# Mask product behind the scores on half the keys, router logits at the unit's beginning, three shared banks dealt out anew

**Profile.** The page is one execution under the profiler, slowest core; times in us unless marked ns, Lnnn a source line. Parts: engine busy times, 40 slices in busy tenths (PEclk is TensorE's granted clock), DMA queues, the critical chain, the costliest instruction groups (busy, mean ns, idle before and its releaser), DMA issues.

```text
span 1419.9 us, 33139 instructions
## 1 busy us (share of the span) xinstructions
PE 1330.2 (94%) x8742; PEld 1042.5 (73%) x8742; DVE 979.4 (69%) x4500; ACT 1058.3 (75%) x2886; POOL 608.1 (43%) x663
## 2 busy tenths in 40 slices
PE   3899999999999999999966799999999999999997
PEld 1456666656666666566555699999999999988886
DVE  3458888888888888888784555555555555547877
ACT  3799999999999999999865266666666666653332
POOL 1002444444444444444452456666666666640000
PEclk9899999999999999999988899999999999999999
DMA  7233354453543544534438555555555555438876
GB/s 237 87 108 121 140 179 138 156 180 120 175 163 133 177 142 154 178 123 159 154 103 262 194 170 169 173 173 173 173 172 171 173 169 169 129 128 305 292 273 203
DMA packets 142820, 241.28 MB, mean 170 GB/s; under 512 B 21035, under 2 KB 106925, under 8 KB 141360
## 3 DMA queue, kind: packets, MB, share of 16 engines
q1 hardware_dynamic: 116528, 171.74, 37.8%
q0 software_dynamic: 26112, 67.42, 13.4%
HBM read 101.68 MB, written 118.00 MB: 155 GB/s over the span
## 4 chain that ended last, share of the span: by engine, by line
PE 65%; ACT 21%; DVE 8%; issue 4%; SPq 1%; DMA 1%; POOL 0%; ACTq 0%; POOLq 0%; DVEq 0%
PE ps L894 9%; PE psT L894 9%; PE psS L904 9%; ACT arena L1018 6%; PE psO L714 5%; PE ps L885 4%; PE ps L729 4%; PE ps L826 3%; ACT arena L1026 3%; PE psT L826 3%; DVE nmax L1332 3%; PE psS L692 3%; PE ps L656 2%; PE psS L835 2%; ACT arena L990 2%
## 5 line engine op out<-in xcount | busy, mean ns | idle before, releaser
L582 POOL DMA_INDIRECT expert_out<-pay,dest x288 | 283.0, 983 | 179.8 <-issue 142.2
L527 POOL DMA_INDIRECT lists<-pay,slot x168 | 165.7, 987 | 224.0 <-issue 48.9
L904 PE MATMUL psS<-arena,history 128*128 x576 | 172.3, 381 | 0.4 <-DVE history L1633 0.4
L894 PEld LDWEIGHTS ps<-pad 128*128 128x128 f32 x1152 | 152.0, 193 | 9.1 <-ACT pad L1188 1.7
L894 PEld LDWEIGHTS psT<-pad,hist_j 128*128 128x128 f32 x1152 | 151.9, 192 | 7.3
L894 PE MATMUL ps<-pad 128*128 128x128 f32 x1152 | 152.8, 276 | 1.5 <-ACT pad L1193 1.5
L894 PE MATMUL psT<-pad,hist_j 128*128 128x128 f32 x1152 | 152.4, 276 | 0.0
L1640 DVE TENSOR_SCALAR pay<-psS,dest 128x256 f32<-128x256 f32 x288 | 139.5, 484 | 1.3 <-DVE dest L1646 0.6
L527 POOL DMA_INDIRECT lists<-arena,slot x88 | 86.8, 986 | 97.5 <-PE psO L714 18.8
L644 PE MATMUL ps<-arena 128*128 128x512 f32 x256 | 118.4, 605 | 0.0
L1026 ACT ACTIVATE arena<-arena,rden 128x256 f32<-128x256 f32 x256 | 113.8, 587 | 0.0
(11 more groups left out here) (234 smaller groups left out, 3415.0 us busy)
## 6 DMA issues: line engine op xcount, KB each, us to landing
lists<-pad SPq DMA_DIRECT2D x72, 516.0 KB, 7.6
pay<-lists SPq DMA_DIRECT2D x288, 129.0 KB, 2.1
arena<-expert_out SPq DMA_DIRECT2D x32, 1024.0 KB, 5.8
pay<-pay SPq DMA_DIRECT2D x40, 384.0 KB, 3.7
x<-in_x SPq DMA_DIRECT2D x32, 256.0 KB
out<-arena SPq DMA_DIRECT2D x32, 256.0 KB, 5.0
arena<-arena SPq DMA_DIRECT2D x20, 384.0 KB, 3.7
arena<-in_ctx SPq DMA_DIRECT2D x32, 192.0 KB
```

The lines of the kernel that those rows point to most:

```text
L527: pool.indirect_dma_start(lists, bass.IndirectOffsetOnAxis(ap=slots(u)[:, j, k:k + 1], axis=0), paid(u)[:, j, k, :], None).then_inc(scat[u ...
L582: pool.indirect_dma_start(expert_out, bass.IndirectOffsetOnAxis(ap=dest[:, t % DESTS, 1:2], axis=0), yy[n], None, bounds_check=T * TOPK - ...
L894: m = pe.matmul(ps[2 + n % 2][:, which * P:(which + 1) * P], w_now[n % 2][:, k, which * I:(which + 1) * I], xsT[:, n % 2, k * P:(k + 1) * ...
L904: pe.matmul(dbank[n % 2][:, 0:D], hh[:, n % 4, :], w_dn[:, at(e, 1), :].rearrange("p a n -> p (a n)"), start=True, stop=True)\
```

**Timings so far.**

| | before |
|---|---|
| median of 3 runs | 1421.45 us |
| profiled execution, its own time | 1421.67 us |
| its span | 1419.9 us |
| TensorE matmuls busy | 1330.2 us (94%) |
| ScalarE busy | 1058.3 us (75%) |
| VectorE busy | 979.4 us (69%) |
| GpSimd busy | 608.1 us (43%) |
| granted TensorE clock, mean | 0.982 |

**Computes.**

```python
kv = concat([xn @ Wkv.T, ln @ Wlkv.T], axis=1)      # 128 context keys, then 128 own keys
qn = rmsnorm(q, qn_g) * SCALE; kn = rmsnorm(k, kn_g) # 4 heads of 64
attn = einsum('bhid,bhjd->bhij', qn, kn)
full_mask = pad(mask, ((0, 0), (0, m)), constant_values=True)
attn = softmax(where(full_mask, attn, -max))
x = x + einsum('bhij,bhjd->bhid', attn, v) @ Wo.T + bo
t = layernorm(x)
logits = t @ router_weight.T                         # sigmoid, best 2 of 4 groups, best 4 experts
x = x + sum_of_4(weight * down(silu(gate t) * up t)) + shared_down(silu(sg t) * su t)
```

**Patch.** The mask's row shrinks from 256 columns a head pair, half of them zeros, to the 128 maskable keys, and is no longer written ahead of the scores: after the two score matmuls of each chunk come two products of the ones with the mask on those 128 columns alone, which close the accumulation. The transposes of the router's input and the logits go from the middle of TensorE's step to its beginning, between the two scores; their copies on ScalarE go with them. The three banks are dealt out anew: both q projections use ps[0], one after the other, k and v of the two blocks use ps[2] and ps[1], and both output projections use ps[1]. ScalarE's and VectorE's orders follow: the first block's weighing and q copies come before the second block's exponentials, and the second block's maxima come behind the assignment of slots. The chain of routing links is divided between two semaphores. The initial calls, the pacing of the scatters and the last units are adapted to it.

```diff
@@ -305,6 +306,14 @@
         def slots(u):
 
             return slot[:, 3 if u.n == UNITS - 1 else u.n % 3]
+
+        def n1_bank(u):
+
+            return ps[2] if (u + 2).exists() else ps[0]
+
+        def rank_bank(u):
+
+            return ps[0] if (u + 3).exists() else ps[4]
...
@@ -506,8 +514,7 @@
             def mask_bias(u):
                 ge(pool, loaded[u.par], 48 * (u.i + 1))
                 ge(pool, s_full, 2 * (u.n - 1))
-                pool.tensor_scalar(mask_row[0:1, u.par, :, :, 0:P],
-                                   mask_u8[0:1, u.n % 4].rearrange("o j (k n) -> o j k n", k=1).to_broadcast([1, 2, 2, P]),
+                pool.tensor_scalar(mask_row[0:1, u.par], mask_u8[0:1, u.n % 4],
                                    NEG, -NEG, ALU.mult, ALU.add).then_inc(mask_ready, 1)
...
@@ -611,69 +618,71 @@
 
             def turn_n1(u):
                 pe.wait_ge(pay_x, 2 * u.n + 2)
-                pe.wait_ge(pa_free, upto(2 * u.n + 8, NB))
+                pe.wait_ge(e_q, upto(u.n + 3, UNITS))
                 ge(pe, e_n, u.n)
+                ge(pe, ranks_read, u.n - 1)
+                bank = n1_bank(u)
                 for j in range(2):
                     for k in range(2):
-                        m = pe.transpose(ps[0][:, k * D + j * P:k * D + (j + 1) * P],
+                        m = pe.transpose(bank[:, k * D + j * P:k * D + (j + 1) * P],
                                          paid(u)[:, j, 0, k * P:(k + 1) * P], ident[:, :])
                 m.then_inc(t_n, 1)
 
+            def project_q(u, j):
+
+                pe.wait_ge(e_x, u.n + 1)
+                if j == 0:
+                    pe.wait_ge(e_c, u.n + 1)
+                    ge(pe, e_k, 2 * u.n)
+                    ge(pe, ranks_read, u.n - 3)
+                else:
+                    pe.wait_ge(pa_free, 2 * u.n + 1)
+                tok = slice(j * P, (j + 1) * P)
+                for k in range(2):
+                    m = pe.matmul(ps[0][:, :], lnT[:, k, tok], w_lat[:, k, 0:2 * D], start=k == 0, stop=k == 1)
+                m.then_inc(pa_full, 1)
+
             def project_kv(u):
 
                 pe.wait_ge(e_c, u.n + 1)
                 ge(pe, e_q, u.n)
-                ge(pe, y_done, 2 * u.n - 3)
-                ge(pe, ranks_read, u.n - 3)
-                for j in range(2):
-                    pe.matmul(ps[2 * j][:, :], cT[:, 2 * j, :], w_ctx[:, j, :], start=True, stop=False)
+                ge(pe, y_done, 2 * u.n - 2)
+                ge(pe, lg_exp, u.n - 2)
+                for j in range(2):
+                    pe.matmul(ps[2 - j][:, :], cT[:, 2 * j, :], w_ctx[:, j, :], start=True, stop=False)
                 for j in range(2):
                     rows = slice(j * KC, (j + 1) * KC)
-                    m = pe.matmul(ps[2 * j][:, :], cT[rows, 1, :], w_ctx[rows, 2, :], start=False, stop=True)
+                    m = pe.matmul(ps[2 - j][:, :], cT[rows, 1, :], w_ctx[rows, 2, :], start=False, stop=True)
                 m.then_inc(pb_full, 2)
 
-            def project_q(u, j):
-
-                pe.wait_ge(e_x, u.n + 1)
-                if j == 0:
-                    ge(pe, y_done, 2 * u.n - 2)
-                else:
-                    pe.wait_ge(pb_free, 2 * u.n + 1)
+            def project_v(u, j):
+
+                pe.wait_ge(pb_free, 2 * u.n + j + 1)
                 tok = slice(j * P, (j + 1) * P)
                 for k in range(2):
-                    m = pe.matmul(ps[1 - j][:, :], lnT[:, k, tok], w_lat[:, k, 0:2 * D], start=k == 0, stop=k == 1)
-                m.then_inc(pa_full, 1)
-
-            def project_v(u, j):
-
-                if j == 0:
-                    pe.wait_ge(pb_free, 2 * u.n + 2)
-                else:
-                    pe.wait_ge(pa_free, 2 * u.n + 2)
-                    ge(pe, e_n, u.n - 2)
-                tok = slice(j * P, (j + 1) * P)
-                for k in range(2):
-                    m = pe.matmul(ps[2 - 2 * j][:, 0:D], lnT[:, k, tok], w_lat[:, k, 2 * D:3 * D],
+                    m = pe.matmul(ps[2 - j][:, 0:D], lnT[:, k, tok], w_lat[:, k, 2 * D:3 * D],
                                   start=k == 0, stop=k == 1)
                 m.then_inc(pc_full, 1)
 
             def turn_k(u, j):
                 pe.wait_ge(scaled[j], u.n + 1)
                 if j == 0:
+                    pe.wait_ge(pc_free, 2 * u.n + 1)
                     pe.wait_ge(e_x, upto(u.n + 2, UNITS))
                 else:
-                    pe.wait_ge(e_k, 2 * u.n + 1)
+                    pe.wait_ge(e_c, upto(u.n + 2, UNITS))
+                bank = ps[2 - 2 * j]
                 for k in range(2):
-                    pe.transpose(ps[1][:, k * D:k * D + P], raw[:, j, 2 * D + k * P:2 * D + (k + 1) * P], ident[:, :])
-                    m = pe.transpose(ps[1][:, k * D + P:(k + 1) * D], raw[:, j, D + k * P:D + (k + 1) * P], ident[:, :])
+                    pe.transpose(bank[:, k * D:k * D + P], raw[:, j, 2 * D + k * P:2 * D + (k + 1) * P], ident[:, :])
+                    m = pe.transpose(bank[:, k * D + P:(k + 1) * D], raw[:, j, D + k * P:D + (k + 1) * P], ident[:, :])
                 m.then_inc(t_k, 1)
 
             def turn_q(u):
                 pe.wait_ge(scaled[1], u.n + 1)
-                pe.wait_ge(e_c, upto(u.n + 2, UNITS))
+                pe.wait_ge(e_k, 2 * u.n + 1)
                 for k in range(2):
                     for j in range(2):
-                        m = pe.transpose(ps[0][:, k * D + j * P:k * D + (j + 1) * P],
+                        m = pe.transpose(ps[2][:, k * D + j * P:k * D + (j + 1) * P],
                                          raw[:, j, k * P:(k + 1) * P], ident[:, :])
                 m.then_inc(t_q, 1)
 
@@ -684,13 +693,14 @@
                 pe.wait_ge(e_k, b + 1)
                 ge(pe, pt_ev, b - 1)
                 bank = score_banks[j]
-                for r in range(2):
-                    pe.matmul(bank[:, r], ones_row[:, :], mask_row[0:1, u.par, j], start=True, stop=False)
                 for ch in range(2):
                     for r in range(2):
                         rows = slice(r * DH, (r + 1) * DH)
-                        m = pe.matmul(bank[:, r, ch], qT[rows, u.par, ch, j, :],
-                                      kT[rows, 2 * u.par + j, ch, :], start=False, stop=ch == 1)
...
                 if j == 0:
-                    pe.wait_ge(pc_free, upto(2 * u.n + 3, NB))
-                    ge(pe, lg_exp, u.n - 1)
-                else:
-                    pe.wait_ge(e_k, upto(2 * u.n + 4, NB))
-                    ge(pe, y_done, 2 * u.n)
+                    pe.wait_ge(pc_free, upto(2 * u.n + 4, NB))
+                ge(pe, y_done, b)
                 for k in range(2):
...
@@ -734,8 +741,8 @@
 
             def logits(u):
                 pe.wait_ge(e_n, u.n + 1)
-                ge(pe, ranks_read, u.n)
-                pe.wait_ge(pc_free, upto(2 * u.n + 7, NB))
+                if not (u + 2).exists():
+                    pe.wait_ge(ranks_read, u.n)
                 for j in range(2):
                     for k in range(2):
                         m = pe.matmul(logits_at(u)[:, j * E:(j + 1) * E], n1T[:, k, j * P:(j + 1) * P], w_r[:, k, :],
@@ -746,8 +753,8 @@
                 pe.wait_ge(ch_done, u.n + 1)
                 pe.wait_ge(before_done, u.n + 1)
                 pe.wait_ge(lg_exp, upto(u.n + 1, UNITS))
-                pe.wait_ge(y_done, upto(2 * u.n + 5, NB - 1))
-                bank = ps[2] if (u + 3).exists() else ps[4]
+                pe.wait_ge(e_k, upto(2 * u.n + 8, NB))
+                bank = rank_bank(u)
                 for j in range(2):
                     o = bank[:, D + (2 + j) * E:D + (3 + j) * E]
                     pe.matmul(o, tri[:, :], chosen[:, u.par, j, :], start=True, stop=False)
@@ -760,31 +767,30 @@
             def step(s):
                 a, cc, r = s + 1, s + -2, s + -3
                 scores(s, 0)
+                if cc.exists():
+                    turn_n1(cc)
                 if r.exists():
                     positions(r)
                 scores(s, 1)
+                if cc.exists():
+                    logits(cc)
                 if a.exists():
+                    project_q(a, 0)
                     project_kv(a)
-                    project_q(a, 0)
                     project_q(a, 1)
                 turn_probs(s, 0)
+                if a.exists():
+                    project_v(a, 0)
+                    project_v(a, 1)
+                if (s + 2).exists():
+                    turn_c(s + 2)
+                mix_values(s, 0)
                 if (s + 2).exists():
                     turn_x(s + 2)
-                if a.exists():
-                    project_v(a, 0)
-                if cc.exists():
-                    turn_n1(cc)
-                mix_values(s, 0)
-                if a.exists():
-                    project_v(a, 1)
-                if cc.exists():
-                    logits(cc)
                 turn_probs(s, 1)
-                if (s + 2).exists():
```

(164 more changed lines are left out.)

7 lines of the change are left out of this document (3 added, 4 removed).

**After the run.** Run time stayed within half a per cent, down by 0.27%.

The change made the kernel slightly faster: 1416.95 us, median of 8 runs, against 1421.63 us of the kernel before in 8 runs; the ratio is 0.9973, 95% interval 0.996 to 0.9986. That is 4.7 us where 11 were forecast. The profiled execution has a span of 1414.3 us.

What follows compares the result with a forecast made beforehand. The prediction took TensorE to bound the attention stage, with ScalarE's 20.9 us per unit a floor not far below. It counted 0.35 us x 32 units, about 11 us saved, giving 1410 us, range 1398 to 1424 us.

Steps and rivals of the forecast that it cites:

- TensorE bounds the attention stage: Attention stage, 32 units of about 21.8 us: TensorE sets the pace, busy 195.4 of 200 us, ScalarE 191.2.
- The wait of ScalarE for the first maxima: Attention unit: ScalarE waits 0.7 us for the first maxima and can fill that with the router's copy.
- The mask saves 0.15 to 0.27 us of TensorE a block: Mask products beside each block's scores: half the columns, 0.3 to 0.5 us saved per unit, 10 to 17 us over 32.
- two more switches between mask and scores: Each block's scores and mask: two more operand switches may eat some of the 0.27 us, leaving 0.15 to 0.27.
- The new order got no gain of its own in the sum: Attention unit: router transposes and logits moved to the front give TensorE work during the 1.24 us maxima; no separate size.
- The stall that it feared ahead of the second transposes of probabilities: TensorE, second block: these transposes may come 0.3 to 0.5 us early for their weighing, costing part of the gain.
- The strongest way to slower: Attention unit: TensorE waits about 0.7 us, mask saves only 0.3; about 1434 us; slower by over 0.2% given 0.17.

**Why the prediction was right in direction and wrong in size.**

The prediction was faster, 1410 us, with 1398 to 1424 us as the range. The time, 1416.95 us, lies within it, but the gain is 4.7 us instead of 11.

**TensorE bounds the attention stage: right.** It was busy for 195.4 of 200 us before and for 198.9 after, at a granted clock of 1.00 both times. What the two blocks of a unit gained or lost in their scores and mask came through in the unit: with all four mask products of a block behind its scores a unit took 21.08 us instead of 21.70, twice the 0.30 us saved in a block. Only with the mask products on 64 rows, where a unit took 20.93 us, did ScalarE, busy for 197.5 of 200 us, become the limit. The wait of ScalarE for the first maxima, which the new order was to fill, was filled: 23.8 us in 30 waits between 60 and 720 us before, 1.3 us in one after.

**The mask saves 0.15 to 0.27 us of TensorE a block: this step failed, with its sign, and it is the main cause of the outcome.** The prediction scaled the mask's 0.53 us by its columns to a saving of 0.27 us and took at most 0.12 us off for two more switches between mask and scores. Both terms were mis-sized: the columns save 0.20 us, and the two switches cost 0.30 us. The columns' saving shows with the four short mask products behind all the scores, where a block's scores and mask took 1.39 us from their first start to that of the next work, against 1.59 us with the two long ones ahead of them, in the same order of work. But the change visits the mask twice a block, and one round trip from the 64-row score products to the one-row mask products and back costs 0.30 us: 1.69 us with two visits, 1.39 us with one. Net the new mask adds 0.10 us a block, some 6 us over 64 blocks. With the old mask put back and all else left new, the kernel took 1410.65 us, ratio 0.992 (0.9906 to 0.9933) to the kernel before; with the new mask alone in the old order it took 1427.41 us, ratio 1.0041 (1.0027 to 1.0054). So the new mask cost 5 to 7 us in either order.

**What a switch costs goes with the change of rows, not of the data type.** With the mask products made on 64 rows like the scores, still in bf16 and still visited twice, a block's scores and mask fell from 1.69 to 1.24 us and the kernel to 1395.06 us, ratio 0.9803 (0.9786 to 0.9819); with the mask in fp32 on one row the scores ahead of it stayed as slow (0.63 us for the two products of a chunk, against 0.51 us on equal rows) and the kernel took 1488.79 us. Whether the number of the rows counts or their place was not tried apart. The Trainium skill says in TensorEngine Tiling (Array Packing), section Key Properties, that changing the tiling mode, and not just the tile, drains TensorE. The traces agree as far as they reach: going on to other rows, the scores of a chunk take 0.64 us to the next start instead of 0.51, and the mask takes 0.21 us to the scores instead of 0.06, of which up to 0.06 us is that the two products on 64 rows run side by side in the two halves. That the engine drains cannot be seen, as the ends of products are modelled.

**The new order got no gain of its own in the sum, only a possible cost: this step failed too, to the other side.** The prediction said that the new order keeps TensorE fed, but its sum counted 0.35 us a unit in all, out of the mask's saving. Yet the two stalls per unit of the old order, which the trace lists as 8.6 us ahead of the second output projection and 7.7 us ahead of the mix of values, were on the path. The new order fills them: TensorE's idle time went from 4.6 to 1.1 us in 200, and with the old mask a unit took 21.48 us instead of 21.81, which is 11 us over the 32 units and agrees with the 11.5 us measured. The prediction had written down 0.5 us of idle time per unit and gave it no term in the sum. That the 11 us of the forecast are the size of what the order alone brings is luck: they were counted for the mask. And that the measured time still lies in the range rests on this uncounted gain, for with the new mask alone the kernel took 1427.41 us, outside it. Which part of the order fills the stalls, the moved router work, the banks or the other engines' orders, was not tried apart.

**The stall that it feared ahead of the second transposes of probabilities: right in place, too large in size.** The chain after goes from the v projection through ScalarE's weighing (1.10 and 0.50 us) to those transposes. TensorE was idle for 1.2 us ahead of them in 200 us, 0.13 us a unit where 0.3 to 0.5 us were feared, and that is about all the idle time that it has left.

**The strongest way to slower did not come:** it was that one bank for both q projections and later maxima make TensorE wait 0.7 us a unit. No wait ahead of a q projection is in the list of TensorE's waits from 60 to 720 us.

In sum: order -11.5 us, mask +5.3 to +6.8 us, result -4.7 us.

**What to carry to other kernels.**

On a TensorE-bound stage, count a small product by its neighbours and not by its columns: how many times the sequence goes over to other rows is a term of the sum, here 0.30 us per round trip against 0.20 us of saved columns. Keep products of one shape together, or pad the small operand with zeros up to the rows of its neighbours. And look at the bounding engine's own short stalls first: 0.5 us a unit looked like nothing beside 21.8, and the 11.5 us that came of filling most of it were more than all that the mask did.

**What was not expected of the hardware.**

Zero rows are cheaper than a change of rows: the mask on 64 rows (63 of them zeros) takes 0.06 us to the next scores, and on one row 0.21 us. Up to 0.06 us of the difference, an estimate from the starts of single products, is that the two products on 64 rows lie in different halves and run side by side.

The fp32 one-row mask also brought TensorE's granted clock down from time to time. Windows of that run:

```profile
455.00:458.30 3.30, 3.30 (x24) 2.40 (x24) 3.20 (x16) 2.37 (x9) 2.04 (x3) 1.00 1.03 329
458.40:461.60 3.20, 3.20 (x5) 1.46 (x6) 3.10 (x23) 1.81 (x5) 0.00 (x0) 0.50 0.73 288
462.00:481.00 19.00, 18.87 (x128) 12.80 (x128) 12.33 (x68) 17.95 (x47) 8.66 (x10) 1.00 0.24 80
```

For some 3 us it is 0.50, that is 1.2 instead of 2.4 GHz, in the midst of the q projections, with TensorE busy all the time before (3.30 of 3.30 us); from 60 to 720 us the granted clock was 0.97 to 1.00 by stretches of that run, together some 14 us of full clock less, and 1.00 in the same stretches of the kernels before and after. Why it falls with that mask alone was not tried, nor why a visit to the fp32 mask takes 0.64 us.
